# Experts whose number SyncE works out from the row, a bias copied ahead, a shift in eight pieces, and earlier router slots

## The diff under test

It does these things.

- SyncE loads one register per flexible chunk, the first row, and divides it by `stride` to get the expert. The first row is loaded ahead of the weights' DMA. For this the clamp of unused chunks is 128 rows lower, and layer 3's stride is the capacity (1280) plus 128 instead of the capacity.
- ScalarE loads no register. VectorE copies the four columns of the chosen expert's bias to a ring `b1c` ahead of each xT copy, and ScalarE reads from there. VectorE's own register load moves there too. The semaphore of xT counts two per chunk in layer 2. VectorE no longer waits for the allotment ahead of chunk 0, but ahead of chunk 8.
- The sum of offset and x is cut into eight pieces of four tiles, which VectorE does behind chunks 16 to 23 of the second experts.
- In pair attention TensorE makes the positions directly behind the scores, and VectorE the slots directly ahead of the residual.

```diff
...
-        self._step(dve, V.tensor_scalar(self.line[:, :], self.line[:, :], float(SLOTS), float(E * self.stride), ALU.add, ALU.min))
+        self._step(dve, V.tensor_scalar(self.line[:, :], self.line[:, :], float(SLOTS), float(E * self.stride - SLOTS), ALU.add, ALU.min))
...
+    b1c = ph.sb("b1c", [P, RING, FC]) if b1_dram is not None else None
+    per_x = 2 if b1_dram is not None else 1
...
     def sync(sp, rows_ready, allotted):
-        def load_first(q):
-            e, k = expert_of(sp, q), q % ROWS
+        def load_first(q, e):
+            k = q % ROWS
             freed(sp, "h_ps", (q - ROWS + 1) * FC)
             sp.dma_start(w1[:, k, :], w1_dram[e, :, :]).then_inc(sems[f"in{k}"], 16)
...
             if q == E:
                 sp.wait_ge(allotted, 1)
+            if q < E:
+                first, e = q * stride, q
+                tile = r.rows_in[first:first + SLOTS, :]
+            else:
+                first = sp.value_load(r.chunk_base[0:1, q - E:q - E + 1], min_val=0, max_val=E * stride - SLOTS)
+                e = first // stride
+                tile = r.rows_in[bass.ds(first, SLOTS), :]
             if q >= ROWS:
-                load_first(q)
-            if q < E:
-                tile = r.rows_in[q * stride:q * stride + SLOTS, :]
-            else:
-                first = sp.value_load(r.chunk_base[0:1, q - E:q - E + 1], min_val=0, max_val=r.rows_in.shape[0] - SLOTS)
-                tile = r.rows_in[bass.ds(first, SLOTS), :]
+                load_first(q, e)
...
-    def scalar(act, allotted):
+    def scalar(act):
...
-            if b1 is not None:
-                if q == E:
-                    act.wait_ge(allotted, 1)
-                e = expert_of(act, q)
...
-                    bias = {"bias": b1[:, columns(e, FC, f, 1)]} if b1 is not None else {}
+                    bias = {"bias": b1c[:, q % RING, f:f + 1]} if b1 is not None else {}
...
         def copy_x(q):
             if not is_chunk(q):
                 return
+            if b1 is not None:
+                if q == E:
+                    dve.wait_ge(allotted, 1)
+                chosen[q] = expert_of(dve, q)
+                freed(dve, "h_ready", (q - RING + 1) * FC)
+                nc.vector.tensor_copy(b1c[:, q % RING, :], b1[:, columns(chosen[q], FC, 0, FC)]).then_inc(sems["xT_ready"], 1)
             passed(dve, "xT_ps", q + 1)
...
             if b2 is not None:
-                e = expert_of(dve, q)
-                nc.vector.tensor_tensor(y[:, q % RING, :], ps_y[q % 2][:, 0:D], b2[:, columns(e, D, 0, D)], ALU.add).then_inc(sems["y_ready"], 1)
+                nc.vector.tensor_tensor(y[:, q % RING, :], ps_y[q % 2][:, 0:D], b2[:, columns(chosen.pop(q), D, 0, D)], ALU.add).then_inc(sems["y_ready"], 1)
...
             passed(dve, "w_in", 16 * w_dmas)
-            dve.wait_ge(allotted, 1)
...
             stored(q - 1)
+            if between is not None:
+                between(q)
...
-        dve.wait_ge(s["gated"], 2)
-        V.tensor_tensor(self.core.x[:, :, :], self.core.x[:, :, :], self.lnp[:, 1, :].unsqueeze(1).broadcast_to([P, NT, D]), ALU.add
-                        ).then_inc(s["shifted"], 1)
+
+    def shift(self, dve, q):
+
+        if not self.is_quad(q):
+            return
+        at = slice(4 * q, 4 * q + 4)
+        dve.wait_ge(self.s["gated"], 2)
+        self.nc.vector.tensor_tensor(self.core.x[:, at, :], self.core.x[:, at, :], self.lnp[:, 1, :].unsqueeze(1).broadcast_to([P, 4, D]), ALU.add
+                                     ).then_inc(self.s["shifted"], 1)
...
             scores(i + 1)
+            router.positions(pe, i - 3, ps_l[:, 256:512])
             turn_p(i)
             turn_x(i + 2)
             values(i)
             project(i + 2)
             project_context(i + 3)
-            router.positions(pe, i - 3, ps_l[:, 256:512])
             router.logits(pe, i - 2, ps_l)
...
+            router.slots(dve, i - 3, ps_l[:, 256:512])
             residual(i)
-            router.slots(dve, i - 3, ps_l[:, 256:512])
...
+        stride = cap + SLOTS
...
+            def shift(q):
+                combine.shift(dve, q - 16)
+            expert.vector(dve, allotted, between=shift)
...
```

More of the change, by code:

```diff
@@ L1472, in sync @@
         for q in range(ROWS):
-            load_first(q)
+            load_first(q, q)
         rows_ready(sp)
@@ L1492, in turn @@
             passed(pe, f"in{q % ROWS}", per_chunk * (q // ROWS + 1))
-            freed(pe, "xT_ready", q - 1)
+            freed(pe, "xT_ready", per_x * (q - 1))
             nc.tensor.transpose(ps_x[q % 2][:, 0:SLOTS], rows[:, q % ROWS, 0:D], core.ident[:, :]).then_inc(sems["xT_ps"], 1)
@@ L1499, in hidden @@
             if f == 0:
-                passed(pe, "xT_ready", q + 1)
+                passed(pe, "xT_ready", per_x * (q + 1))
             freed(pe, "h_ready", (q - 1) * FC + f + 1)
@@ L1529, in tensor @@
             before = e
-    def scalar(act, allotted):
+    def scalar(act):
         nc.scalar.preload_act_table(act_func)
-        if b1 is not None:
-            passed(act, "w_in", 16 * w_dmas)
         for q in range(N):
-            if b1 is not None:
-                if q == E:
-                    act.wait_ge(allotted, 1)
-                e = expert_of(act, q)
             for f in range(FC):
@@ L1549, in scalar, with vector @@
                     nc.scalar.activation(sT[:, f, :], ps_h[f][:, 0:SLOTS], act_func).then_inc(sems["s_ready"], 1)
-    def vector(dve, allotted):
+    def vector(dve, allotted, between=None):
+        chosen = {}
         def gated(q, f):
@@ L1604, in psum_free @@
     def psum_free(pe):
-        passed(pe, "xT_ready", N)
+        passed(pe, "xT_ready", per_x * N)
         passed(pe, "h_ready", N * FC)
         passed(pe, "y_ready", 2 * N)
-    end = {"w_in": 16 * w_dmas, "xT_ps": N, "xT_ready": N, "h_ps": N * FC, "h_ready": N * FC, "y_ps": N, "y_ready": 2 * N}
+    end = {"w_in": 16 * w_dmas, "xT_ps": N, "xT_ready": per_x * N, "h_ps": N * FC, "h_ready": N * FC, "y_ps": N, "y_ready": 2 * N}
     end.update({f"in{k}": per_chunk * len(range(k, N, ROWS)) for k in range(ROWS)})
@@ L1715, in prepare, with gain @@
         pool.memset(self.eps_once[:, :], LN_EPS).then_inc(self.s["filled"], 1)
-    def shift(self, dve):
+    def gain(self, dve):
         V, s = self.nc.vector, self.s
@@ L1779, in update @@
         pool.wait_ge(s["gated"], 2)
-        pool.wait_ge(s["shifted"], 1)
+        pool.wait_ge(s["shifted"], q + 1)
         pool.wait_ge(s["normed"], 4 * q + 4)
@@ L2301, in pair_programs, with linear_programs @@
     return Programs(sync, tensor, scalar, vector, gpsimd), rows_sent, psum_free, done, router.s["allotted"]
-def linear_programs(nc, core, ph, before, gate, wq_dram, wkv_dram, null_kv, lnq_g, lnq_b, lno_g, lno_b, wout_dram, r, wr_dram, cap, route_gate):
+def linear_programs(nc, core, ph, before, gate, wq_dram, wkv_dram, null_kv, lnq_g, lnq_b, lno_g, lno_b, wout_dram, r, wr_dram, stride, cap, route_gate):
     HD = 64
@@ L2376, in linear_programs @@
     W_DMAS = 11
-    router = Router(nc, ph, core, r, wr_dram, cap, cap=cap, clamp=1e4)
+    router = Router(nc, ph, core, r, wr_dram, stride, cap=cap, clamp=1e4)
     ps_l = ps_ym[:, 2 * D:2 * D + 64]
@@ L2952, in pairs_to_end @@
             a["L3_xattn_ln_q_b"], a["L3_xattn_ln_out_g"], a["L3_xattn_ln_out_b"], a["L3_xattn_Wout"],
-            r3, a["L3_ffn_Wr"], cap, 7)
+            r3, a["L3_ffn_Wr"], stride, cap, 7)
         own.release_psum()
@@ L2956, in pairs_to_end @@
         third, third_weights, third_stored, _, _ = slotted_programs(
-            nc, core, Part(phase, "l3e", "right"), held, r3, cap, a["L3_ffn_W1"], a["L3_ffn_W2"],
+            nc, core, Part(phase, "l3e", "right"), held, r3, stride, a["L3_ffn_W1"], a["L3_ffn_W2"],
             ACT.Silu, w3_dram=a["L3_ffn_W3"], earlier=used)
@@ L2991, in _ @@
             pairs.scalar(act)
-            expert.scalar(act, allotted)
+            expert.scalar(act)
             attention.scalar(act)
-            third.scalar(act, third_allotted)
+            third.scalar(act)
             last.scalar(act)
@@ L2999, in _ @@
             pairs.vector(dve)
-            combine.shift(dve)
-            expert.vector(dve, allotted)
+            combine.gain(dve)
+            def shift(q):
+                combine.shift(dve, q - 16)
+            expert.vector(dve, allotted, between=shift)
             attention.vector(dve)
```

1 line of the change is left out of this document (removed).

## What the kernel has to compute

```python
...
h = jnp.einsum('bsd,edf->bsef', x, w1) + b1
h = jax.nn.gelu(h, approximate=False)
expert_out = jnp.einsum('bsef,efd->bsed', h, w2) + b2
out = jnp.einsum('bse,bsed->bsd', gate_probs, expert_out)
mu = out.mean(-1, keepdims=True)
var = out.var(-1, keepdims=True)
out = (out - mu) / jnp.sqrt(var + EPS) * ln_g + ln_b
...
```

## Baseline

| what | value |
|---|---|
| median of three runs | 1522.02 us |
| profiled execution | 1530.68 us |
| its span | 1528.9 us |
| TensorE busy (matmul) | 1168.2 us, 76% |
| VectorE busy | 960.3 us, 63% |
| ScalarE busy | 784.5 us, 51% |
| GpSimd busy | 837.9 us, 55% |
| mean granted clock | 0.887 of full speed |
| pair attention | about 646 to 786 us |
| second experts | 786 to 949 us |
| third attention | 949 to 1292 us |
| third experts | 1294 to 1499 us |

### Profiler output for the unedited kernel

The page is one execution under the profiler, slowest core; times in us unless marked ns, Lnnn a source line. Parts: engine busy times, 40 slices in busy tenths (PEclk is TensorE's granted clock), DMA queues, the critical chain, the costliest instruction groups (busy, mean ns, idle before and its releaser), DMA issues.

```text
span 1528.9 us, 39431 instructions
## 1 busy us (share of the span) xinstructions
PE 1168.2 (76%) x12350; PEld 983.7 (64%) x12350; DVE 960.3 (63%) x2996; ACT 784.5 (51%) x2054; POOL 837.9 (55%) x1103
## 2 busy tenths in 40 slices
PE   2888882972888859877438987598888972999991
PEld 1666762861776647656438887366666662999991
DVE  3788882217899967668732222488778874555554
ACT  2676661321788835455226665566555651333333
POOL 0365766342777713375754443576888885333334
PEclk9999995895899989978559999699999995999996
DMA  5222310734233266051126666500000301677775
GB/s 144 88 101 95 95 40 29 208 116 138 98 110 100 72 267 233 12 174 38 52 69 178 179 178 179 141 2 2 16 17 17 102 23 43 210 233 229 227 227 166
DMA packets 144391, 177.76 MB, mean 116 GB/s; under 512 B 18986, under 2 KB 94268, under 8 KB 144192
## 3 DMA queue, kind: packets, MB, share of 16 engines
q1 hardware_dynamic: 133504, 154.22, 32.9%
q0 software_dynamic: 10688, 21.06, 4.0%
HBM read 119.16 MB, written 57.23 MB: 115 GB/s over the span
## 4 chain that ended last, share of the span: by engine, by line
PE 26%; POOL 8%; issue 7%; DVE 6%; SPq 4%; DMA 3%; ACT 3%; POOLq 0%; DVEq 0%; ACTq 0%
PE l3e_ps_h L1502 4%; PE l3e_ps_h L1504 4%; PE l3e_ps_y L1513 4%; POOL l_rows_in L1080 3%; DMA l2e_rows<-l_rows_in 2%; PE l2e_ps_h L1502 2%; PE l3a_ps_kv L2546 2%; PE l3a_ps_ym L2617 2%; PE l2e_ps_y L1513 1%; POOL l3a_cms L2439 1%; PE l3a_ps_q L2530 1%; SPq L1483 1%; SPq L1468 1%; DVE x L686 1%; POOL l3a_nvt L2456 1%
## 5 line engine op out<-in xcount | busy, mean ns | idle before, releaser
L1549 ACT ACTIVATE l3e_sT<-l3e_ps_h 128x128 f32<-128x128 f32 x284 | 78.8, 278 | 134.2 <-PE l3e_ps_h L1504 129.9
L1594 POOL DMA_INDIRECT l_rows_out<-l3e_y,l3e_target x71 | 68.8, 970 | 137.9 <-DVE l3e_y L1577 131.7
L1546 ACT ACTIVATE l2e_hT<-l2e_ps_h,l2e_b 128x128 f32<-128x128 f32 x284 | 101.2, 368 | 83.8 <-PE l2e_ps_h L1502 72.3
L1558 DVE TENSOR_TENSOR l3e_hT<-l3e_sT,l3e_ps_h 128x128 f32<-128x128 f32 x284 | 81.8, 288 | 85.3 <-ACT l3e_sT L1549 70.5
L1594 POOL DMA_INDIRECT l_rows_out<-l2e_y,l2e_target x71 | 68.9, 971 | 91.9 <-DVE l2e_target L1571 79.4
L1502 PE MATMUL l2e_ps_h<-l2e_xT,l2e_w 128*128 128x128 f32 x568 | 111.5, 280 | 0.5 <-DVE l2e_xT L1565 0.5
L1502 PE MATMUL l3e_ps_h<-l3e_xT,l3e_w 128*128 128x128 f32 x568 | 111.0, 277 | 0.5 <-DVE l3e_xT L1565 0.5
L1504 PE MATMUL l3e_ps_h<-l3e_xT,l3e_w 128*128 128x128 f32 x568 | 110.6, 277 | 0.0
L1513 PE MATMUL l2e_ps_y<-l2e_w,l2e_hT 128*128 (+1 forms) x568 | 110.2, 277 | 0.0
L1513 PE MATMUL l3e_ps_y<-l3w_w,l3e_hT 128*128 (+1 forms) x568 | 109.3, 275 | 0.0
L1502 PEld LDWEIGHTS l2e_ps_h<-l2e_xT,l2e_w 128*128 128x128 f32 x568 | 89.6, 199 | 0.8 <-DVE l2e_xT L1565 0.8
(11 more groups left out here) (550 smaller groups left out, 3756.4 us busy)
## 6 DMA issues: line engine op xcount, KB each, us to landing
l3e_w<-in_L_ffn_W SPq DMA_DIRECT2D x142, 256.0 KB
l2e_w<-in_L_ffn_w SPq DMA_DIRECT2D x79, 256.0 KB, 4.4
l_rows_in<-l1f_empty SPq DMA_DIRECT2D x34, 528.0 KB, 7.4
l1a_side<-in_fside_Bx16xSxS SPq DMA_DIRECT2D x32, 512.0 KB, 3.5
l0e_w<-in_L_ffn_w SPq DMA_DIRECT2D x32, 256.0 KB, 3.1
l_rows_in<-l0a_fill_rows SPq DMA_DIRECT2D x15, 528.0 KB, 2.7
l_rows_out<-l0a_fill_rows SPq DMA_DIRECT2D x12, 512.0 KB, 3.6
l2e_rows<-l_rows_in SPq DMA_DIRECT2D x71, 66.0 KB
```

The source lines that it names most:

```text
L1546: nc.scalar.activation(hT[:, q % 2, f, :], ps_h[f][:, 0:SLOTS], act_func, **bias).then_inc(sems["h_ready"], 1)
L1549: nc.scalar.activation(sT[:, f, :], ps_h[f][:, 0:SLOTS], act_func).then_inc(sems["s_ready"], 1)
L1558: nc.vector.tensor_tensor(hT[:, q % 2, f, :], sT[:, f, :], ps_h[f][:, SLOTS:2 * SLOTS], ALU.mult).then_inc(sems["h_ready"], 1)
L1594: pool.indirect_dma_start(out=r.rows_out, out_offset=bass.IndirectOffsetOnAxis(ap=target[:, q % RING:q % RING + 1], axis=0), in_=y[:, q % ...
```

## Expected

It took SyncE's register loads to bound the second experts, GpSimd's scatters the stretch before, TensorE the third experts. Terms -19.1 - 3.6 + 4.6 - 1.2 = -19.3 us, from the median 1522.02, gave 1502.7; range 1496 to 1511.

## Measured

The edit saved 1.3% of the run time.

The changed kernel took 1503.46 us, the median of four runs (1500.68 to 1510.16); the kernel before, on the same chip, 1523.32 (1521.98 to 1526.43). The ratio is 0.9873, 95% interval 0.9836 to 0.9911. Two later measurements, with the experiments, gave 0.988 and 0.987. The forecast was 1502.7 us. The profiled execution took 1504.53 us, with a span of 1502.8.

The account below looks back on a forecast made before the run.

Parts of the forecast that it names:

- Part 1: Second experts: with one register load on SyncE, TensorE's 1.89 us per chunk binds; net 19.1 us less.
- A: Second experts: SyncE still binds, its division taking 0.37 to 0.66 us; gain 8 us smaller, 1511; chance 0.08.
- E: SyncE, both expert stages: division costs more than the load it replaces; slower, about 1591 at 1.3 us; chance 0.04.
- F: SyncE's queue: 1.09 us is the DMA's own pace, not the load's; no gain there, about 1522; chance 0.04.
- C: Second experts: rows come late, a step averaging 2.0 us; 7 us lost, 1510; chance 0.09.
- 0.43 apart and then a pause: Sign in SyncE's queue, second experts: its pair of DMAs come 0.43 us apart, then a pause.
- Part 2: End of pair attention: the sum in eight pieces no longer holds up a GpSimd scatter; 3.6 us less, bounds 0 to 3.6.
- rival B: Second experts: GpSimd's stores and the shift's pieces block each other; 6.6 us lost, 1509; chance 0.08.
- Part 3: Pair attention: slots come earlier but value products stand behind positions, delaying quad 5's scatters; 4.6 us more, bounds 0 to 8.
- 1.3 us per iteration in those of quads 0 to 2 and about 0.6 in that of quad 3: Pair attention: VectorE's stall before the residual, waiting for value products; 4.5 us together.
- Part 4: End of second experts: third attention's weights come sooner as SyncE runs ahead; 1.2 us less, bounds 0 and 1.67.
- Rival D: Pair attention gains: clock stays high, no stall, quad 3 starts 2 us sooner; -2 for +4.6, 1496; chance 0.07.

Follow-up runs that it names:

- load and shift: The kernel before with only SyncE's one register load and the shift in pieces; 1508.22 us, ratio 0.9868.

## Looking back

### Why the prediction was right, and where its terms were off

**Part 1, SyncE's load: right, in size too.** It gave 126.6 us for chunk 3 to 70 and charged 1.1 for biases and pieces: 127.7. Measured 127.38 in the changed kernel. (The 1.1 was not lost to the pieces: C is 127.36 without them. 0.5 lies in the step, 127.09 with the load alone.) The load alone gives it, without it the old pace is back. The register load's price was the right reading of the two gaps in the earlier trace rows. The division, for which no row stood, is at most 1.66 - 1.52 = 0.14 us, under the 0.37 at which SyncE would bind again; rivals A, E and F fall with it. C falls too: after the start TensorE never waits for rows, at 205 GB/s. The sign "0.43 apart and then a pause" came out otherwise: 0.51, and the pause lies between weights and rows. One thing it missed: it took the move of VectorE's register load as covered. The move brings the y sum 0.62 us forward, which is worth some 0.9 us at the stage's end and 0.8 beside the pieces of the shift.

**Part 2, the shift: right.** Forecast 3.6, measured 3.6 (load and shift against the kernel before) and 3.2 (against the shift undone in the changed kernel, where the scatter came 0.4 later into the sum). The pieces took 0.68 us each and not 0.55, but they fell into a gap of GpSimd's stores: no store near them is longer than 0.97, and rival B is out. They are free only with VectorE's load moved; with the biases undone they cost 1.1 us in C (128.2 against 127.09), by late copies of xT and not by stores. VectorE's pieces and GpSimd's stores around them in the changed kernel:

```profile
822.22 0.68 DVE L1736 TENSOR_TENSOR x<-x,l2c_lnp 128x512 f32<-128x512 f32 x1
824.12 0.68 DVE L1736 TENSOR_TENSOR x<-x,l2c_lnp 128x512 f32<-128x512 f32 x1
```

```profile
821.18 0.97 POOL L1600 DMA_INDIRECT l_rows_out<-l2e_y,l2e_target  x1 [0.93 <-DVE l2e_y L1580]
823.08 0.97 POOL L1600 DMA_INDIRECT l_rows_out<-l2e_y,l2e_target  x1 [0.93 <-DVE l2e_y L1580]
```

A store ends at 822.15, the piece runs from 822.22 to 822.90, the next store starts at 823.08.

**Part 3, positions and slots: the mechanism right, the size too small.** Forecast +4.6, measured +5.9 (pair edit alone) to +6.5 (against the edit undone). The step that failed is the stall per turn, "1.3 us per iteration in those of quads 0 to 2 and about 0.6 in that of quad 3", and 3.3 in the next. The residuals waited 2.02, 1.50, 1.06, 2.00 and 2.73 us, and the last turn's slots 0.53 for their positions, together 9.8 where the forecast had 7.8. The last turn is right (2.73 + 0.53 = 3.26 against 3.3); quads 0 to 2 have 4.6 instead of 3.9, and quad 3 has 2.00 instead of 0.6. Quad 3's was worked out with the value products as short as they were in that turn before (those of 723.72 took 1.13 us). Now they start at 728.74, when the granted clock is already low (725 to 730: 0.50, where the kernel before had 0.69), and take 2.05. The stated bound, "all products at the low clock ... +8", held.

**Part 4, the stage's end: right.** Forecast -1.2, the stretch fell by 1.29 and the 1.67 us wait is gone, as it is with SyncE's edit alone, and with SyncE's two loads back a wait of 2.07 us is there again. But the stretch scatters by 1.3 us, and with the biases undone most of the gain is lost (6.7 to 6.9 against 7.08): the wait's end is SyncE's doing, and what the stretch gains by it depends on the last y sums as well, which the forecast did not see.

**The sum.** By stretches: -19.45, -1.29 and +2.61 give -18.1, with up to -1.6 for chunks 0 to 3; the medians give -19.9, the forecast was -19.3. That it is so near is partly luck: part 3's loss was taken 1.3 to 1.9 us too small, which the pace of chunk 3 to 70 gives back only by 0.3, and the rest is scatter, which is larger than the difference. Luck is also in chunk 0's start, at 788.04 where "within 3 us of 788" was asked: P and the stretch ahead of it put it 3.1 us later, but the first stretch happened to be 3.25 shorter.

What the three other parts bring together can be read from the stretches too: P, C and E add up to 229.6 us with SyncE's edit alone, 231.7 in the changed kernel and 224.3 with the positions behind the values. Beside SyncE's one load the change as it stands loses some 2 us, and with one line moved it gains some 5. The ratios say the same more roughly: 0.9844, 0.987 to 0.988, and 0.9823.

Rival D is out for this change, since no stall needs the positions behind the values; in that order its size comes true, by the order and not by the clock, with P 1.6 to 1.9 us shorter than in the two kernels with the old order and the shift in pieces (90.36 against 92.00 and 92.26).

### What to carry to other kernels

When an engine has an idle tenth, look at the queue that feeds it for equal distances without a pause; a DMA behind its own register load came every 1.09 us, one with its address at hand every 0.43, and a number that can be worked out from another register is cheaper than a second load. Moving a consumer earlier pays only if its producer isn't moved ahead of something else that the same consumer needs: the product that waits for VectorE's latest result belongs behind those that VectorE waits for. A long VectorE sum over on-chip memory should not lie beside GpSimd's indirect DMAs when these are the path; cut in pieces and put behind other work it cost nothing, as long as nothing that the pieces delay was already late.

### What the runs showed of the hardware that was not expected

- A register division costs SyncE's queue at most 0.14 us, against 0.66 for a register load.
- A scatter that starts inside a VectorE sum or comparison of two on-chip operands ends 0.85 us after that instruction, in all eight cases in the pair attentions of the fourteen traces: 4.55, 4.54, 4.16 and 4.16 us beside the 128x4096 sum, and 1.45 three times and 1.16 once beside a 128x504 comparison of 0.68 us. One of the latter, in the kernel before:

```profile
763.16 0.68 DVE L1119 TENSOR_TENSOR l2a_rt_more<-l2a_rt_starts,l2a_rt_ends 128x504 f32<-128x504 f32 x1
763.24 1.45 POOL L1080 DMA_INDIRECT l_rows_in<-l2a_rt_rows,l2f_slot  x1 [0.30 <-issue]
```

- A scatter that starts inside a reduction, which has one operand, keeps its 0.97 us: the one at 771.01 in the changed kernel, inside the reduction of 1.05 us that began at 770.79. Nor does a product of 128x512 hold one up when one of its two operands comes from TensorE's accumulators (l3a_ps_o): the scatter of the third attention at 1060.41, inside such a product of 0.69 us that began at 1060.36, took 0.97. And a scatter already under way when the 128x4096 sum begins is not held up (0.97 in the kernel before), nor is the sum (4.43).
- A step of 128x512 of that sum took 0.68 us, where an eighth of the whole was 0.55.
- Single executions of the same kernel lay up to 14 us apart (1504.24 to 1518.3), and between the profiled executions the stretches that no edit touched scatter by 8.1 us (the first 643 us) and 5.3 (the third attention), against 0.03 in the 67 steps bound by TensorE alone (127.36 to 127.39 in seven traces).
